# One operand from PSUM for VectorE's squeeze, checks and row picking in a three-layer graph network

## The edit

- Picking: the multiply with the one-hot of the edge types reads the products from PSUM, in two halves, in the step in which they are copied to SBUF, and no longer the copy in SBUF. The PSUM banks are free only after it. The sum over the types stays one operation from SBUF to SBUF; the picked rows go to a ring of six.
- Squeeze: each pass over the 1079 columns goes in pieces of 256 (the first build in pieces of 128; the packing likewise, not shown), and the intermediate lies in PSUM (`held_int`, `held_all`) in place of SBUF.
- Checks: in pieces of 512, with the intermediate in a PSUM bank.
- The unpacking of the squeezed indices keeps its operations and moves to a place ahead of the step's node work.

```diff
             need(eng, sems.tabd, st.n)
+            if trim:
+                need(eng, sems.pick, PICKS * st.n - 1)
...
-                if trim:
-                    need(nc.scalar, sems.pick, 3 * (st.n - UNROLL + 1))
...
-                nc.tensor.wait_ge(sems.pick, 3 * (st.n + 1))
+                nc.tensor.wait_ge(sems.pick, PICKS * (st.n + 1))
                 for u in range(st.u + 1):
-                    r = TAIL if st.b - st.u + u == BLOCKS - 1 else P
+                    b = st.b - st.u + u
+                    r = TAIL if b == BLOCKS - 1 else P
                     ins = nc.tensor.matmul(ps_self[:, u * P:(u + 1) * P],
-                                           own_row[0:r, u * D:(u + 1) * D], ident[0:r, :],
+                                           own_row_of(b, r), ident[0:r, :],
                                            start=False, stop=u == st.u)
                 ins.then_inc(sems.joined, st.u + 1)
 
+        PICKS = 4
+        OWN_ROWS = 6
+
+        def own_row_of(b, r=P):
+            k = b % OWN_ROWS
+            return own_row[0:r, k * D:(k + 1) * D]
+
         def dve_pick(layer, sems, st):
 
 
-            v, k, done = nc.vector, st.u % 2, 3 * st.n
+            v, k, done = nc.vector, st.u % 2, PICKS * st.n
             if layer == 0:
                 v.wait_ge(s_kind, 16 * (st.n + 1))
             v.tensor_scalar(chosen[:, k, :], columns[:, 0:R], kind_of[:, st.b:st.b + 1], None,
                             ALU.is_equal).then_inc(sems.pick, 1)
-            v.wait_ge(sems.taba, st.n + 1)
-            v.wait_ge(sems.tabd, st.n + 1)
             v.wait_ge(sems.pick, done + 1)
-            v.tensor_tensor(
-                out=picked[:, :].rearrange("p (r e) -> p r e", r=R),
-                in0=tab[:, st.u, :].rearrange("p (r e) -> p r e", r=R),
-                in1=chosen[:, k, :].unsqueeze(2).to_broadcast([P, R, D]),
-                op=ALU.mult).then_inc(sems.pick, 1)
-            need(v, sems.joined, st.n - st.u)
-            v.wait_ge(sems.pick, done + 2)
-            v.tensor_reduce(out=own_row[:, st.u * D:(st.u + 1) * D],
-                            in_=picked[:, :].rearrange("p (r e) -> p e r", r=R), axis=AX,
-                            op=ALU.add).then_inc(sems.pick, 1)
+            for h in range(2):
+                if h:
+                    v.wait_ge(sems.taba, st.n + 1)
+                part = slice(h * R // 2, (h + 1) * R // 2)
+                v.tensor_tensor(
+                    out=picked[:, h * H:(h + 1) * H].rearrange("p (r e) -> p r e", r=R // 2),
+                    in0=ps_tab[h][:, :].rearrange("p (r e) -> p r e", r=R // 2),
+                    in1=chosen[:, k, part].unsqueeze(2).to_broadcast([P, R // 2, D]),
+                    op=ALU.mult).then_inc(sems.pick, 1)
+
+        def dve_own_row(sems, st):
+
+
+            need(nc.vector, sems.joined, st.n - OWN_ROWS + 1)
+            nc.vector.wait_ge(sems.pick, PICKS * st.n + 3)
+            nc.vector.tensor_reduce(out=own_row_of(st.b),
+                                    in_=picked[:, :].rearrange("p (r e) -> p e r", r=R), axis=AX,
+                                    op=ALU.add).then_inc(sems.pick, 1)
 
...
                 nc.vector.tensor_copy(tab[:, st.u, 0:H], ps_tab[0][:, :]).then_inc(sems.tabd, 1)
+                if trim:
+                    dve_pick(layer, sems, st)
...
-            st = stage(PRODUCTS[layer] + 2) if trim and layer < 2 else None
+            st = stage(PRODUCTS[layer] + 1) if trim and layer < 2 else None
             if st is not None:
-                dve_pick(layer, sems, st)
+                dve_own_row(sems, st)
...
-            d, e = slot_of(2 * c, c, I32), slot_of(2 * c + 1, c, I32)[:, 0:ROW]
-            differ, steps = slot_of(2 * c + 1, c)[:, 0:ROW], slot_of(4, c)[:, 0:ROW]
+            d, e = slot_of(2 * c, c, I32), slot_of(2 * c + 1, c, I32)
+            misfit, steps = slot_of(2 * c + 1, c), slot_of(4, c)
             col = slice(c, c + 1)
             if k == 0:
                 v.wait_ge(s_halves[c], 16 * 2 * LOADS2[c])
@@ -1203,22 +1219,24 @@
                                 in1=fewest[0:r, col], op=ALU.is_lt)
                 v.tensor_tensor(out=faults[0:r, c, 3:4], in0=low2[0:r, col],
                                 in1=least2[0:r, col], op=ALU.is_lt)
-                linked(v.tensor_tensor(out=steps, in0=d[:, 1:ROW + 1], in1=d[:, 0:ROW],
+            if k == FIT_BEATS - 1:
+                linked(v.tensor_reduce(out=faults[0:r, c, 0:1], in_=misfit[:, 0:ROW], axis=AX,
+                                       op=ALU.add))
+                return
+            at, w = k // 2 * 512, min(512, ROW - k // 2 * 512)
+            part, held = slice(at, at + w), bank[3][0:r, 0:w]
+            if k % 2 == 0:
+                linked(v.tensor_copy(held, d[:, part]))
+                linked(v.tensor_tensor(out=steps[:, part], in0=d[:, at + 1:at + w + 1], in1=held,
                                        op=ALU.subtract))
-            elif k == 1:
-                linked(v.tensor_tensor(out=differ, in0=e, in1=d[:, 0:ROW], op=ALU.not_equal))
-            elif k == 2:
-                linked(v.tensor_tensor(out=differ, in0=differ, in1=steps, op=ALU.mult))
-            elif k == 3:
-                linked(v.scalar_tensor_tensor(out=steps, in0=steps, scalar=-1.0, in1=steps,
-                                              op0=ALU.add, op1=ALU.mult))
-            elif k == 4:
-                linked(v.tensor_tensor(out=differ, in0=differ, in1=steps, op=ALU.add))
-            else:
-                linked(v.tensor_reduce(out=faults[0:r, c, 0:1], in_=differ, axis=AX,
-                                       op=ALU.add))
-
-        FIT_LINKS = HALVES * (FIT_BEATS + 2)
+            if k % 2 or w < 512:
+                linked(v.tensor_tensor(out=held, in0=e[:, part], in1=held, op=ALU.not_equal))
+                linked(v.scalar_tensor_tensor(out=held, in0=held, scalar=-1.0,
+                                              in1=steps[:, part], op0=ALU.add, op1=ALU.add))
+                linked(v.tensor_tensor(out=misfit[:, part], in0=held, in1=steps[:, part],
+                                       op=ALU.mult))
+
+        FIT_LINKS = HALVES * (3 * 5 + 3)
...
+        PIECE = 2 * P
+        held_all = bank[5][:, 2 * P:4 * P]
+        held_int = held_all.bitcast(I32)
...
             def closer(bit, low_bits):
 
-                moved = steps_int[:, 0:ROW]
-                span = ROW - (1 << bit)
-                linked(v.tensor_scalar(moved, word, low_bits + bit, 1, ALU.logical_shift_right,
-                                       ALU.bitwise_and))
-                linked(v.tensor_tensor(out=moved, in0=word, in1=moved, op=ALU.mult))
-                linked(v.tensor_tensor(out=word, in0=word, in1=moved, op=ALU.subtract))
-                linked(v.tensor_tensor(out=word[:, 0:span], in0=word[:, 0:span],
-                                       in1=moved[:, 1 << bit:ROW], op=ALU.add))
+                by = 1 << bit
+                for at in range(0, ROW, PIECE):
+                    w = min(PIECE, ROW - at)
+                    piece, moved = word[:, at:at + w], held_int[0:r, 0:w]
+                    linked(v.tensor_scalar(moved, piece, low_bits + bit, 1,
+                                           ALU.logical_shift_right, ALU.bitwise_and))
+                    linked(v.tensor_tensor(out=moved, in0=piece, in1=moved, op=ALU.mult))
+                    linked(v.tensor_tensor(out=piece, in0=piece, in1=moved, op=ALU.subtract))
+                    to = max(at - by, 0)
+                    if at + w > by:
+                        behind = word[:, to:at + w - by]
+                        linked(v.tensor_tensor(out=behind, in0=behind,
+                                               in1=moved[:, to + by - at:w], op=ALU.add))
 
...
                 if beat == BUILD_KIND:
                     v.wait_ge(s_halves[c], 16 * LOADS2[c] * (4 if c == 0 else 5))
                     need(v, s_unpacked, 2 * c)
-                    linked(v.tensor_tensor(out=steps, in0=d[:, 1:ROW + 1], in1=d0,
-                                           op=ALU.subtract))
-                    for j in range(0, ROW, P):
-                        w = min(P, ROW - j)
-                        ins = v.tensor_scalar(line[:, j:j + w], columns[0:r, 0:w], float(j), None,
-                                              ALU.add)
-                    linked(ins)
-                    linked(v.scalar_tensor_tensor(out=line, in0=d0, scalar=low, in1=line,
-                                                  op0=ALU.subtract, op1=ALU.subtract))
-                    linked(v.scalar_tensor_tensor(out=line, in0=line,
-                                                  scalar=-float(1 << KIND_BITS),
-                                                  in1=kind[:, 0:ROW], op0=ALU.mult, op1=ALU.add))
-                    linked(v.tensor_tensor(out=word, in0=line, in1=steps, op=ALU.mult))
+                    for at in range(0, ROW, P):
+                        w = min(P, ROW - at)
```

(73 more changed lines are left out.)

## What the kernel has to compute

```python
# layer 0: messages
edge_in = x[src] * edge_weight[:, None]
agg = segment_sum(relu(edge_in @ W_msg + b_msg), dst)
x = layernorm(x + relu(agg @ W_out + b_out))
# layers 1 and 2: one table of 8 products per node; its row (type, src) is gathered for each edge
def rgcn(x, W, SW, b):
    xt = einsum('nd,rde->rne', x, W)
    agg = segment_sum(xt[edge_type, src], dst)
    return relu(agg + x @ SW + b)
x = layernorm(x + rgcn(rgcn(x, w1, sl1, b1), w2, sl2, b2))
```

## Baseline

| what | value |
|---|---|
| three runs | 6243.37, 6246.33, 6247.5 us; median 6246.33 |
| profiled execution | 6251.45 us, span 6249.7 us |
| busy | POOL 4685.3 us (75%), PE 3053.7 (49%), DVE 2579.5 (41%), ACT 607.0 (10%) |
| DVE busy in tenths, 40 slices of 156 us | 6777787656566533333333332212122121221 and on |
| chain that ended last | POOL L686 48%, issue 15% |
| waits of GpSimd | issue 1462.9 us in 4799 gaps of 0.3 us at most; rel_table<-tab 68.0 us in 2, the longer 48.4 us |

### Its profile

One profiled execution on the slowest core, in us unless ns is written; L12 is line 12 of the kernel. 1 busy time (PEld: TensorE's weight loads), 2 busy tenths in 40 slices (PEclk: granted clock), 3 DMA queues, 4 the chain that ended last, 5 costly groups with the idle time before them and its releaser, 6 DMA issues.

```text
span 6249.7 us, 44182 instructions
## 1 busy us (share of the span) xinstructions
PE 3053.7 (49%) x11892; PEld 2343.2 (37%) x11892; DVE 2579.5 (41%) x5024; ACT 607.0 (10%) x1334; POOL 4685.3 (75%) x4831
## 2 busy tenths in 40 slices
PE   6354554555555544454554555554444444444444
PEld 5333433343433333333333333333333333333333
DVE  6777787656566533333333333332212122121221
ACT  3111211121111100000000000000000000000000
POOL 6777777777777757777777777776777777777776
PEclk8666676667666666666666666665555555555555
DMA  6232222222222222222222222222222222222222
GB/s 175 56 88 85 80 84 80 85 81 85 85 81 85 80 69 75 78 79 75 79 78 75 78 76 77 79 75 66 60 60 60 59 60 60 60 59 59 60 60 56
DMA packets 265738, 468.90 MB, mean 75 GB/s; under 512 B 102460, under 2 KB 155364, under 8 KB 265476
## 3 DMA queue, kind: packets, MB, share of 16 engines
q0 software_dynamic: 154112, 315.93, 19.5%
q1 hardware_dynamic: 108132, 148.59, 6.9%
q10 hardware_dynamic: 3232, 1.44, 0.1%
HBM read 343.56 MB, written 122.05 MB: 75 GB/s over the span
## 4 chain that ended last, share of the span: by engine, by line
POOL 48%; issue 15%; PE 0%; DMA 0%; DVE 0%; POOLq 0%; ACT 0%; DVEq 0%; ACTq 0%; SPq 0%
POOL rows L686 48%; PE bank L1010 0%; POOLq L601 0%; DMA rows<-rel_table,rel_index 0%; DMA rel_table<-tab 0%; PE bank L774 0%; DVE tab L1056 0%; PE bank L1023 0%; ACT tab L953 0%; DVE y L1081 0%; POOLq L126 0%; DVE picked L1039 0%; DVE stats L1085 0%; ACT feat L962 0%; DVE normed L1066 0%
## 5 line engine op out<-in xcount | busy, mean ns | idle before, releaser
L686 POOL DMA_INDIRECT rows<-rel_table,rel_index x3152 | 3024.3, 959 | 1028.2 <-issue 960.2
L774 PE MATMUL bank<-onehot,rows 128*128 128x128 f32 x9632 | 2187.0, 402 | 3072.7 <-ACTq L660 2129.8
L774 PEld LDWEIGHTS bank<-onehot,rows 128*128 128x128 f32 x9632 | 1908.7, 295 | 3469.7 <-ACTq L660 2387.0
L686 POOL DMA_INDIRECT rows<-msg_table,msg_index x1600 | 1591.3, 995 | 487.7 <-issue 484.1
L765 DVE TENSOR_TENSOR agg<-agg,bank 128x128 f32 x602 | 172.0, 286 | 2893.6 <-PE bank L774 2893.0
L734 DVE TENSOR_TENSOR onehot<-bank,place 128x1024 f32<-128x1024 f32 x602 | 732.2, 1217 | 17.2 <-ACT agg L937 3.8
L751 DVE SCALAR_TENSOR_TENSOR rows<-rows,weight,bank 128x128 f32<-128x128 f32 x1600 | 442.5, 341 | 520.1 <-DMA rows<-msg_table,msg_index 520.0
L1010 PE MATMUL bank<-wr,feat 128*128 128x512 f32 x784 | 637.1, 963 | 3.8 <-ACT feat L969 2.7
L657 ACT ACTIVATE rows<-rows 128x512 f32<-128x512 f32 x416 | 261.2, 629 | 1528.7 <-DVE rows L751 1528.6
L1046 DVE TENSOR_REDUCE place<-picked 128x128 f32<-128x1024 f32 x196 | 370.5, 1890 | 20.0 <-DVE picked L1039 0.5
L1010 PEld LDWEIGHTS bank<-wr,feat 128*128 128x128 f32 x784 | 229.1, 322 | 199.1 <-issue 191.9
(11 more groups left out here) (124 smaller groups left out, 1067.7 us busy)
## 6 DMA issues: line engine op xcount, KB each, us to landing
rel_table<-tab SPq DMA_DIRECT2D x196, 512.0 KB, 2.8
rows<-rel_table,rel_index POOLq DMA_INDIRECT x3152, 2.5
rows<-msg_table,msg_index POOLq DMA_INDIRECT x1600, 2.5
x_dram<-normed SPq DMA_DIRECT2D x98, 64.0 KB, 2.8
xin<-x_dram SPq DMA_DIRECT2D x98, 64.0 KB, 2.1
xin<-in_x_dram SPq DMA_DIRECT2D x97, 64.0 KB
out_dram<-normed SPq DMA_DIRECT2D x97, 64.0 KB, 2.1
tab<-in_x_dram SPq DMA_DIRECT2D x24, 256.0 KB, 4.1
```

Source lines behind the costliest of these rows:

```text
L686: nc.gpsimd.indirect_dma_start(rows[:, u, t, :], None, table, bass.IndirectOffsetOnAxis(ap=table_index[:, g, t:t + 1], axis=0)).then_inc(s ...
L774: ins = nc.tensor.matmul(ps_edge[k][:, 0:P], rows[:, st.u, t, :], onehot[:, k, t, :], start=t == 0, stop=t == TPG - 1)
```

## Measured

Change in run time: -1.8%.

The changed kernel took 6133.11 us (median of 4 runs, 6131.15 to 6136.27), the kernel before 6245.28 us in the same comparison: a ratio of 0.9821, 95% interval 0.9804 to 0.9838. The profiled execution has a span of 6131.4 us against 6249.7 us, 118.3 us less. The medians differ by only 112.2 us, as the profiled execution of the kernel before (6251.45 us) took longer than all four of that comparison; where its extra 6 us lie can't be read from one trace.

What follows compares the result with a forecast made beforehand. GpSimd's successive gathers were taken to set the time. From 6246 us, 121 us of stretched gathers come off and 9 us are added: 6134 us, 8 times in 10 between 6114 and 6162.

Steps and rivals of the forecast that it cites:

- 121 us taken away: Stretched gathers: 45.7 us in layers 1 and 2 plus 79.3 us in the first layer, less 4 us for the unpacking.
- 9 us added: Perhaps 6 us in the drains before new layers, plus 3 us for longer squeeze beats and the checks.
- The reason: GpSimd's successive gathers set the time; VectorE operations reading two SBUF operands stretch them, and one PSUM operand avoids that.
- the cost of a pick: Gathers stretched under VectorE's two-SBUF-operand multiply: 45.7 us in layer 1, 46 us given to the picks in the first layer.
- The undisturbed gather: GpSimd's gathers at 0.945 us each: 2978.6 us for 3152 gathers, 1512.0 us for 1600 of the first layer.
- 4 us had been left for the unpacking: The unpacking stays, so 4 us of the first layer's stretched gathers remain.
- The picks' share of layer 0 and the squeeze's: Of 79.3 us in the first layer, 46 us to picks, about 33 to squeeze and unpacking, which read SBUF twice.
- the drain before each new layer: PSUM tables held about 1.5 us longer per block, hidden in a step, show here: perhaps 6 us in all.
- the squeeze's longer beats and the checks: Pieces lengthen a squeeze beat some 3 us on VectorE; the eight-group ring absorbs most; 3 us allowed, checks included.
- The way to a slower kernel that was named: VectorE limits the squeeze's 34 steps, 25 us in place of 20.6: 150 us, end near 6275 us; slower: chance 0.03.
- an operand in PSUM to cost VectorE nothing: Reading one operand from PSUM adds no VectorE time; the onehot compare of 1024 columns takes 1217 ns.

## Review

### Why the prediction was right, and where two of its terms were off

The forecast was 6134 us, from 121 us taken away and 9 us added; 6133.11 us were measured. The reason held. Both sizes were too small, by 16.1 and 9.8 us in the traces, and mostly cancelled; that the medians then came within 1 us of the forecast is luck, as the traces are 118.3 us apart and the medians 112.2.

**The main cause: a gather that starts while VectorE multiplies two SBUF operands is held until that operation ends, and then needs 0.8 us more.** GpSimd's gathers set the time, and the change cut their sum by 137.1 us. With only the picks' multiplies reading SBUF again, everything else as changed, the kernel took 6191.98 us, 58.9 us more, of which the gathers took 57.4. With 188 extra multiplies of two SBUF operands in the last layer it took 6197.96 us; with the same multiplies reading one operand from PSUM, 6134.33 us. With both operands in SBUF, 62 of the 64 gathers that began well inside such a multiply were held; with one in PSUM, none of 62. Shown, then, for these multiplies is that the operand's place decides, not the amount of VectorE's work. That is also what the Trainium skill says, in "SBUF — State Buffer", section "Who interferes with whom": an instruction of VectorE with two SBUF inputs contends with one of GpSimd that reads SBUF, one with at most one SBUF input outside the 2-port modes doesn't, and whichever goes first has the port. By that rule, the traces agree: the gather 0.13 us ahead of the multiply took 0.94 us, the one 0.10 us behind it 1.93 us. That the gather's read of its indices from SBUF is what waits is an inference that no run here separates.

**What was called the cost of a pick: confirmed, with a mechanism that was not in the forecast.** The forecast took the sum of stretched gathers, 46 us a layer, and asked for no more. Its size depends on length and on timing. A held gather ended 0.8 us after the operation, and a free one takes 0.94 us, so it lost what was left of the operation when it started, less 0.13 us. A longer operation is both hit more often and costs more when hit: in layer 1, with the multiply in its new place and both operands in SBUF, 98 whole multiplies held 91 gathers by 0.64 us each, and 196 halves held 127 by 0.24 us each. In its old place the whole multiply held only 52, but by 0.87 us each. In times: a whole multiply of 1024 columns from SBUF 6238.89 us, two halves from SBUF 6191.98 us, two halves from PSUM 6133.11 us. So 46.9 us came from halving and 58.9 us from the operand, if the halving is taken first. With the operand in PSUM the halving should have nothing left to save, as the 188 extra whole multiplies from PSUM held no gather; in the picks' place this wasn't run.

**Taken away: forecast 121 us, measured 137.1 us.** The undisturbed gather was put at 0.945 us; after the change it takes 0.943 us in the last two layers and 0.944 us in the messages, which is 4.9 us and, with what was still held taken in, 0.9 us over all of them. 4 us had been left for the unpacking, which keeps both operands in SBUF; they are in these sums too, as only about 1 us of held gathers remained. The first 64 gathers, 6.3 us shorter, had been left out; before the change, ten of them were held under the checks' two-operand passes. So 121 + 4.9 + 0.9 + 4 + 6.3 = 137.1 us.

**The picks' share of layer 0 and the squeeze's.** The forecast gave 46 us of layer 0 to the picks and 33 to squeeze and unpacking. From the trace of the kernel before, about 54 us of the stretched time in layer 0 lay under the picks' multiplies, and 45 us in layer 1, so some 27 us in layer 0 were the squeeze's and the unpacking's. The forecast put them down to operations that read SBUF twice. That is not all: the squeeze's shift has one input, and with both it and its result in SBUF all 28 gathers that began well inside it were held, by 4.7 us in all; with the result in PSUM, in the changed kernel, none of 29. With only the squeeze's scratch back in SBUF the kernel took 6147.32 us, 14.2 us more; the rest probably went with the pieces of 256 in place of 1079 columns, as halving did for the picks. That last step is argued from the halving of the picks, not run by itself.

**Added: forecast 9 us, measured 18.8 us.** For the drain before each new layer 6 us were allowed; the two waits for the table grew by 12.0 us, from 68.0 to 80.0. The next block's features can be copied only after both half multiplies. Where the drain leads into layer 1, before the change this copy began 0.81 us after the products' copy:

```profile
2221.47 0.69 DVE L1056 COPY tab<-bank 128x512 f32<-128x512 f32 x1 [0.49 <-PE bank L1010]
...
2222.28 0.28 ACT L962 ACTIVATE feat<-bank 128x128 f32<-128x128 f32 x1 [0.21 <-DVE tab L1056]
```

After the change it began 2.27 us behind:

```profile
2149.56 0.69 DVE L1070 COPY tab<-bank 128x512 f32<-128x512 f32 x1 [2.00 <-PE bank L1010]
2150.17 0.22 DVE L1042 TENSOR_SCALAR chosen<-columns,kind_of 128x8 f32<-128x8 f32 x1
...
2150.42 1.29 DVE L1049 TENSOR_TENSOR picked<-bank,chosen 128x512 f32<-128x512 f32 x2
...
2151.83 0.28 ACT L962 ACTIVATE feat<-bank 128x128 f32<-128x128 f32 x1 [1.67 <-DVE picked L1049]
2152.16 3.35 PE L1010 MATMUL bank<-wr,feat 128*128 128x512 f32 x4 [2.63 <-ACT feat L962]
```

The 1.5 us for one block were sized rightly here (2.27 - 0.81 = 1.46). But the drain into layer 1 has six such copies, whose lags grew by 0.3 to 2.2 us and by 8.2 us in all, and the wait there grew from 48.4 to 57.0 us; that before layer 2 grew from 19.6 to 23.0. The forecast's 6 us stand for four blocks in both. When the multiplies read SBUF, in halves, and the hold on the PSUM banks was taken away, the two waits fell from 79.4 to 72.7 us; what the 4.7 us above the 68.0 us of the kernel before come from stays open.

For the squeeze's longer beats and the checks 3 us were allowed. GpSimd's waits for a free place in the ring grew by 16.5 us, but 14.1 of those are the one wait where layer 0 begins, and it ate an earlier start: the first gather from the message table came at 106.0 us, before at 105.1. In the steps of the squeeze the ring did take up the load, as forecast.

**The way to a slower kernel that was named, VectorE as the limit during the squeeze, was near.** VectorE's busy time in the stretch from 150 to 500 us, before and after:

```profile
150.00:500.00 350.00, 267.27 (x550) 0.65 0.27 73
```

```profile
150.00:500.00 350.00, 324.68 (x859) 0.68 0.27 75
```

It rose from 76% to 93% of the stretch, and GpSimd still waited for the ring only 1.5 us in that stretch, all of it between 200 and 400 us. There were some 7% left. The forecast took an operand in PSUM to cost VectorE nothing. That held for the multiplies, but not for the squeeze's shift: in pieces of 256 columns it took 425 ns with its result in PSUM, and 323 to 341 ns with it in SBUF.

### What to carry to other kernels

Where GpSimd issues gathers one behind the other and sets the time, look at minimum, median and maximum of a gather, not at its mean: a median of 0.945 us with a maximum of 1.9 us says that something holds single ones, and the timeline names it. Give long two-operand operations of VectorE one operand in PSUM; where none can be moved, cut them into pieces, which saved 46.9 of 105.8 us here. Look at one-input operations too: here a shift from SBUF to SBUF held gathers, and a sum of 1.9 us did not. Then count what holds the PSUM banks longer in a drain, block by block, as that part is not hidden.

### What the runs showed of the hardware that was not expected

- The order of starts decides, within a few hundredths of a microsecond. In the last layer with the extra multiplies, every gather that began up to 0.02 us after a multiply's start took its usual time, and every one that began 0.04 us or more after it, and with more than 0.13 us of it left, was held. A gather that had begun 0.13 us before a multiply of two SBUF operands took 0.94 us; one that began 0.10 us after it took 1.93 us. Of the 188 extra multiplies of two SBUF operands, 66 held a gather, by 0.94 us on average, and the others none.
- A held gather ends 0.8 us after the end of the operation, nearly always: 5201.62 against 5200.80 us in layer 2, and 3004.96 against 3004.15 us for the gather of 1.87 us in the kernel before.
- One input in SBUF is not always harmless. VectorE's sum over the picks, 1.9 us long with its one input in SBUF, holds no gather: it runs as before in the changed kernel, and no gather of layers 1 and 2 takes over 0.961 us there. The squeeze's shift of 1079 integers, 0.72 us long with input and result in SBUF, does: in the kernel before, a gather that began 0.04 us after it took 1.46 us.
- The multiply takes nearly the same time with either source: the extra multiplies of 1024 columns 1229 ns on average from two SBUF operands and 1213 ns with one in PSUM, the picks' halves of 512 columns 693 and 689 ns.
